# A column of logits broadcast over 125 nodes: transposition in place of a product with the identity

## The diff under test

For each half tile, one column of `nlog`, read 125 times with stride zero, is the stationary operand of TensorE, and the 128x128 identity the moving one. Before, this is an ordinary float32 product; after, the same operands go through TensorE's transposition. The output in PSUM, the waits and all other instructions stay.

```diff
@@ -874,7 +874,7 @@
                         if l == 0 and reused(k, 2, 1):
                             pe.wait_ge(s_eas, k - 2)
                         for u in range(G):
-                            mm = t.matmul(ps[0:PB, 4, u * P:(u + 1) * P], nlog[:, r, u:u + 1].to_broadcast([P, PB]), ident[:, :], start=True, stop=True)
+                            mm = t.transpose(ps[0:PB, 4, u * P:(u + 1) * P], nlog[:, r, u:u + 1].to_broadcast([P, PB]), ident[:, :])
                         if l == 0:
                             pe.wait_ge(s_sT_out, k - 1)
                             for u in range(G):
```

## The program it belongs to

```python
xl = x @ Wl
xr = x @ Wr
ee = eattr @ We
xj = xl[src]
h = jax.nn.leaky_relu(xj + xr[dst] + ee, SLOPE)
logits = h @ att
m = jax.ops.segment_max(logits, dst, n)
ex = jnp.exp(logits - m[dst])
denom = jax.ops.segment_sum(ex, dst, n)
alpha = ex / denom[dst]
out = jax.ops.segment_sum(xj * alpha[:, None], dst, n)
```

## The kernel as it stood

| what | before |
|---|---|
| time, median of 3 runs (lowest to highest) | 4261.37 us (4259.78 to 4262.93) |
| span of the profiled execution | 4253.5 us |
| PE (matmul) busy | 3528.9 us, 83% |
| PEld (weight load) busy | 2754.0 us, 65% |
| DVE (VectorE) busy | 2948.5 us, 69% |
| ACT (ScalarE) busy | 2682.6 us, 63% |
| POOL (GpSimd) busy | 2146.5 us, 50% |
| the changed product, first to last start | 181.6 to 3386.7 us |
| shares of the chain that ended last | PE 38%, issue 24%, POOL 13%, DVE 8%, DMA 7% |

### Profiler output for the unedited kernel

The page is one execution under the profiler, slowest core; times in us unless marked ns, Lnnn a source line. Parts: engine busy times, 40 slices in busy tenths (PEclk is TensorE's granted clock), DMA queues, the critical chain, the costliest instruction groups (busy, mean ns, idle before and its releaser), DMA issues.

```text
span 4253.5 us, 102568 instructions
## 1 busy us (share of the span) xinstructions
PE 3528.9 (83%) x18573; PEld 2754.0 (65%) x18574; DVE 2948.5 (69%) x9946; ACT 2682.6 (63%) x9033; POOL 2146.5 (50%) x2831
## 2 busy tenths in 40 slices
PE   5899999999999998768888888888888862389994
PEld 4687877877778785655666666666666542356663
DVE  4588888888888887757777777777777779611112
ACT  1488888888888886427777777777777742221110
POOL 0366666666666662126666666666666502611110
PEclk8999999999999999889999999999999985589997
DMA  5345444454545452034544445555545345312215
GB/s 125 86 119 118 120 118 119 119 119 118 118 119 120 118 119 52 10 78 116 119 118 119 117 119 117 119 118 119 118 119 117 93 82 115 99 64 80 79 50 130
DMA packets 305902, 448.96 MB, mean 106 GB/s; under 512 B 53042, under 2 KB 243925, under 8 KB 305854
## 3 DMA queue, kind: packets, MB, share of 16 engines
q0 software_dynamic: 94080, 246.19, 23.0%
q1 hardware_dynamic: 211774, 202.24, 20.4%
HBM read 398.56 MB, written 49.36 MB: 105 GB/s over the span
## 4 chain that ended last, share of the span: by engine, by line
PE 38%; issue 24%; POOL 13%; DVE 8%; DMA 7%; DVEq 3%; SPq 2%; POOLq 2%; ACT 1%; ACTq 0%
POOL xj L623 11%; PE ps L867 8%; PE ps L901 6%; DMA xj<-xl_table,src_slot 6%; PE ps L997 5%; PE ps L987 5%; PE ps L877 4%; PE ps L852 3%; POOL src_slot L619 2%; PE ps L881 2%; PE ps L889 2%; PE ps L908 1%; DVE zs L1282 1%; PE ps L827 1%; DVEq L1219 1%
## 5 line engine op out<-in xcount | busy, mean ns | idle before, releaser
L623 POOL DMA_INDIRECT xj<-xl_table,src_slot x1760 | 1758.7, 999 | 1009.3 <-POOL src_slot L619 664.0
L867 PE MATMUL ps<-xj,Es 128*125 128x256 f32 x3520 | 956.3, 394 | 258.8 <-ACT Es L703 160.2
L901 PE MATMUL ps<-XR,ST 128*128 x3520 | 942.7, 392 | 47.0 <-DVE ST L1272 34.7
L867 PEld LDWEIGHTS ps<-xj,Es 128*125 128x125 f32 x3520 | 604.1, 189 | 466.5 <-ACT Es L703 264.0
L1282 DVE TENSOR_TENSOR zs<-xj,ps 128x514 f32<-128x514 f32 x880 | 605.6, 688 | 379.7 <-issue 314.3
L1259 DVE CUSTOM_DVE_ANT_0 zs<-zs,att_relu 128x256 f32<-128x256 f32 x1760 | 846.7, 481 | 1.9 <-ACT zs L697 1.4
L697 ACT ACTIVATE zs<-zs 128x512 f32<-128x512 f32 x880 | 551.6, 627 | 314.9 <-DVE zs L1282 294.8
L901 PEld LDWEIGHTS ps<-XR,ST 128*128 128x128 f32 x3520 | 614.4, 195 | 116.1 <-issue 59.5
L877 PE MATMUL ps<-ident,nlog 128*125 128x128 f32 x3520 | 589.5, 291 | 68.4 <-DVE nlog L1259 67.6
L877 PEld LDWEIGHTS ps<-ident,nlog 128*125 128x125 f32 x3520 | 466.1, 189 | 270.4 <-DVE nlog L1259 150.0
L715 ACT ACTIVATE ETs<-mk,new_min 125x256 f32<-125x256 f32 x880 | 447.2, 508 | 193.6 <-DVE new_min L1250 183.4
(11 more groups left out here) (238 smaller groups left out, 4513.0 us busy)
## 6 DMA issues: line engine op xcount, KB each, us to landing
dst_b<-dst_rows SPq DMA_DIRECT2D x880, 128.0 KB
xj<-xl_table,src_slot POOLq DMA_INDIRECT x1760
XR<-in_L_ffn_w SPq DMA_DIRECT2D x16, 1024.0 KB, 7.7
ST<-ea_rows SPq DMA_DIRECT2D x880, 2.0 KB
xl_table<-XL SPq DMA_DIRECT2D x10, 1124.4 KB
tok_buf<-mpos SPq DMA_DIRECT2D x1, 7838.5 KB
XR<-tok_buf SPq DMA_DIRECT2D x8, 899.5 KB
y_tok<-mpos SPq DMA_DIRECT2D x1, 6144.0 KB
```

The source lines that it names most:

```text
L623: g.indirect_dma_start(xj[:, s, u, :], None, xl_table[l], bass.IndirectOffsetOnAxis(src_slot[:, s, u:u + 1], 0)).then_inc(s_xj[s], 16)
L867: mm = t.matmul(ps[0:PB, 6, 0:D], Es[:, s, u, :], xj[:, r, u, 0:D], start=u == 0, stop=u == G - 1)
L901: mm = t.matmul(ps[:, 2 * s + u, 0:W], ST[:, r, u * P:(u + 1) * P], XR[:, bass.ds(blocks[j], 1), :].rearrange("p o w -> p (o w)"), start=T ...
```

## Timing with the edit

Run time stayed within half a per cent, up by 0.24%.

The changed kernel takes 4270.46 us (median of 12 runs, 4265.21 to 4277.8); the kernel before takes 4261.69 us beside it (12 runs, 4256.19 to 4270.79). The ratio is 1.0024, 95% interval 1.0016 to 1.0033: slower by about 9 us. Repeated on another chip, it was 4261.78 against 4250.31 us, ratio 1.0027 (1.0016 to 1.0038).

The account below looks back on a forecast made before the run. The prediction took POOL, with no time left over, to pace the edge loops, so TensorE's saved work could shorten only the drains, by at most 2.7 us in all; it forecast 4,259 us, range 4,246 to 4,269.

Parts of the forecast that it names:

- POOL paces the edge loops, not TensorE: Edge loops of both layers: POOL has no time left over, its copy waits for next to nothing; mean step 3.33 us.
- TensorE loses about 236 us of work: Broadcast in the edge loops: four matmul records per step become two, 589.5 us becoming 353.4 us, 0.27 us less per step.
- Only the drains can shorten: After each layer's last gather: at most five steps of 0.27 us, so 1.3 us per layer, 2.7 us in all.
- The strongest way to a slower end: Edge loops: VectorE and ScalarE, released earlier, meet gathers more often, adding some 6 ns each, for 4,270 us; slower 0.11.
- the rival: Edge-loop gathers some 6 ns longer each, met more often by VectorE and ScalarE, for 4,270 us; chance of slower 0.11.

## Review

### Why the prediction was wrong

The forecast was no change: 4,259 us, 4,246 to 4,269, with 0.69 for a time within 0.2% and 0.11 for slower. Measured were 4270.46 us against 4261.69, ratio 1.0024 (1.0016 to 1.0033).

**The main cause.** The change takes work off TensorE, which doesn't pace the edge loops, and the kernel pays for the lighter load: layer 1's loop becomes 3.9 us longer and its drain, the steps left after the last gather, 2.3 us longer, of 8.9 us between two traces from one chip. With each transposition done twice, so that TensorE has as many records as before, the kernel is back at 1.0004 (0.9995 to 1.0013). With the ordinary product kept but only half of the columns broadcast, it takes 1.0035 (1.0021 to 1.0048) of before. So it isn't the transposition that costs. The traces show two places:

- *Layer 1's loop is longer.* It takes 1475.6 to 1479.1 us in all four traces with less work on TensorE in layer 1, and 1468.1 to 1471.9 us in all five with the old amount there, among them one in which the broadcast was made short and a filler product put beside it. (One of the four, 1477.6 us, has slower quick instructions of POOL, worth 4.4 us; without them it would be near 1473, an estimate.) On one chip the gain is 3.9 us: gathers 878.9 to 881.6 us, index copies 86.6 to 87.9 us, idle time the same 504.1 us.
- *A drain that runs in part at half clock is longer.* Of layer 1's drain six traces have the granted clock at 1.00, and it takes 10.5 to 11.0 us; three have 0.71 to 0.74, and it takes 12.4 to 13.0 us, all three with the lighter TensorE. In these three the clock falls 5 to 6 us after the last gather's end, in the six 13 to 14 us after it, behind the drain; one of the six is the changed kernel's first trace. A group of four aggregating products takes 2.05 us at half clock instead of 1.1. Layer 2's drain takes 10.2 us at 1.00, 11.6 to 12.0 us at 0.85 to 0.86, 12.0 to 12.3 us at 0.72 to 0.73, and 13.5 us at 0.65. But there the kernel before has 0.86 and 11.9 us in one of its two traces, so what the change adds to this drain isn't shown.

On one chip these make 3.9 + 2.3 + 1.4 = 7.6 us, the last of them layer 2's drain; layer 2's loop gave 1.9 us back there, and the rest of the 8.9 us between the two spans, some 3 us, is in the stretches between and around. In the changed kernel's first trace the drains take 10.7 and 12.0 us, against 11.0 and 11.9 in the first trace of before, so the drains are no fixed part of the cost. Transposing in layer 1 alone costs 0.15% (1.0006 to 1.0023) and in layer 2 alone 0.07% (0.9998 to 1.0016), which add to 0.22%.

Point by point:

- *POOL paces the edge loops, not TensorE, though the chain of waits names TensorE first.* Right. After the change POOL's gathers, copies and gaps again fill 1,001 of 1,000 us, and the index copy waits for nothing. Reading the attention weights of VectorE's weighted sums from PSUM, with the last three of 256 features left out, cut the gathers from 999 to 970 ns and made the whole kernel 1.3% faster (0.9866, 0.9850 to 0.9883).
- *TensorE loses about 236 us of work, 0.27 us per step.* Mis-sized. The broadcast went from 589.5 to 405.3 us, 184 us less: a record takes 313 ns on average instead of 291. And TensorE as a whole lost only 85 us, as other products became longer: the aggregating ones went from 394 to 405 ns, those with `XR` from 392 to 399, together 61 us.
- *Only the drains can shorten, by at most 1.3 us per layer.* This is the step that failed, twice over. It put the change of the loops at nothing, and layer 1's loop became 3.9 us longer by its gathers and copies. And it had the sign of the drains wrong, as it took TensorE's speed as given. With less work in the loop the granted clock there fell (0.99 to 0.98 in layer 1, 0.97 to 0.95 in layer 2), and on that chip the low clock reached into the drains, where TensorE does pace: 10.7 to 13.0 us in layer 1, and 10.2 to 11.6 us in layer 2, where the kernel before can have it too.
- *The strongest way to a slower end: VectorE meets the gathers more, about 6 ns each, 4,270 us.* The time came out by luck, as half of it came by another road. Gathers rose by 3 ns (999 to 1002) in layer 1 and not in layer 2 (997 to 996). "More often" was wrong as well for the gathers. Counted in the traces of one chip, 221 second gathers of layer 1 overlapped a weighted sum before and 205 after; those took 1,011 ns on average before and 1,018 after, and those that met none 958 and 957 ns. Of the first gathers 373 overlapped one before and 369 after, at 1,019 and 1,025 ns. So the gathers' meetings became costlier, not more; only the index copies met more sums, 81 instead of 67. That the running minimum is released earlier is not enough for it: with the broadcast short and early, but a filler product behind it so that TensorE's later products come about as late as before, layer 1's loop took 1471.6 us, as in the kernel before. Whether it is those later products that come too early isn't shown.
- *The range.* Its upper end, 4,269, was set just below the rival's time of 4,270, and slower got a chance of 0.11, though 5 ns on a gather were known to make 9 us. A kernel paced by an engine that others can stretch deserved more on that side.

Open: by which steps TensorE's load moves VectorE's sums against POOL in layer 1. It doesn't show as a slower POOL around a fall of the clock: in the changed kernel's trace of the second chip, steps that start within 10 us of one average 3.35 us in layer 1, as the others do. With VectorE's attention weights in PSUM the change still cost 7.5 us between medians of four runs each (4202.93 and 4210.41). In the traces of that pair, drains at clock 0.65 made 3.4 and 3.0 us, and layer 1's loop was 4.3 us longer. POOL's quick instructions, 2 to 4 ns longer in the second of them, are worth about as much, so the loop's own gain seems to be gone there; one pair of traces doesn't settle it. Open, too, is by which part of its lighter load TensorE's clock falls earlier in the drain.

### What to carry to other kernels

Find the pacer by who has no idle time left, not by who has the largest share of a chain; then ask of a change elsewhere what it does to the pacer's own instructions and to the clock of the engine that it relieves. Work saved on TensorE where it isn't the pacer can cost: here the clock was lower in a drain, just where TensorE becomes the pacer. The gain was to be had at the pacer: a VectorE operand moved to PSUM was worth 1.3%, in a trial that left three of 256 features out of the sum, against the 0.24% that the saved products lost.

### What was not expected of the hardware

- TensorE's clock fell to half more, not less, with less work: in layer 2's loop the granted clock is 0.97 before and 0.95 after, and it was 0.97 again with the same transpositions done twice. Transpositions alone don't lower it; the ordinary product on half of the columns gave 0.94.
- VectorE's two-input sum stretches POOL's indirect gathers, not only its copies: second gathers that meet none take 957 ns, those that meet one some 1,011 to 1,018 ns. With one input in PSUM they take 963 ns, and the mean of all gathers is 970 ns.
- POOL's quickest instructions differ a little between executions of unchanged code: second gathers 957 or 961 ns, index copies 193 or 195 ns, from the start of the program on. Over 2,640 such instructions that is up to 9 us, as much as the effect studied. Two of the eleven traces have the longer ones, both with the change in the kernel; two others of the changed work (the same kernel on another chip, and layer 1 alone) have the shorter ones, and whether the change has a part in it isn't known.
